# Every job of a unit in a slot of its own on every engine, and the gate and up weights turned in front of the first scan

### Which function is being tuned?

```python
x = x + mamba(layernorm(x))
x = x + ffn(layernorm(x))

def step(s, inp):                        # for every token, head and state
    d_t, u_t, B_t, C_t = inp
    dA = jnp.exp(d_t[..., None] * A)
    s = s * dA + (d_t * u_t)[..., None] * B_t[:, :, None, :]
    y_t = jnp.einsum('bhdn,bhn->bhd', s, C_t)
    return (s, y_t)

def fp4_quant_dequant(x):                # blocks of 16 along the last axis
    scale = jnp.maximum(jnp.max(jnp.abs(xb), axis=-1, keepdims=True) / 6.0, 1e-12)
    idx = jnp.searchsorted(_MID, jnp.abs(xb / scale))
    return (_GRID[idx] * jnp.sign(xb) * scale).reshape(shape)

def ffn(x):                              # fp4_linear rounds both operands
    h = silu(fp4_linear(x, w_gate)) * fp4_linear(x, w_up)
    return fp4_linear(h, w_down)
```

### What does the change do?

Each job has its own line with its own slot, in an order within the step that is new on all five engines; jobs that ran together (the spreading of B two steps ahead, the sums of two pairs, the exponentials six steps ahead) stand alone. The scale of v moves from behind scan 5 to between the product and the scan of step 6, the scale of h from behind scan 11 to behind scan 14. On GpSimd a weigh job no longer comes with every second step. The gate and up weights are turned together after unit -1, directly in front of the first scan, and no longer after units -3 and -2. The jobs themselves are the same. In the cut below, lines that lie between two shown ones (waits, moved helpers) are partly left out.

```diff
-        PLACE_AFTER = {-3: W_GATE, -2: W_UP, 0: W_DOWN}
+        PLACE_AFTER = {-1: (W_GATE, W_UP), 0: (W_DOWN,)}
...
+                if w := due("scan", -4):
+                    decay_of(w, 0)
+                if w := due("scan", -4):
+                    decay_of(w, 2)
...
+                if w := due("scan", 9):
+                    decay_of(w, 9)
...
-                if n % 2 == 0:
-                    w = u if n else u + -1
-                    if w.within(UNITS):
-                        weigh(w, (n - 2) // 2 % PAIRS)
-                if t := due("post", 22):
+                if w := due("scan", 5):
+                    weigh(w, 2)
+                if w := due("scan", 23):
...
+                if t := due("post", 21):
                     pool.tensor_tensor(blocks(v2[:, :]), blocks(v2[:, :]), spread(vs[:, 2, :], DM // BLK),
                                        ALU.mult).then_inc(v_norm, 1)
-                if t := due("post", 26):
+                if w := due("scan", 8):
+                    weigh(w, 3)
+                if t := due("post", 24):
                     pool.tensor_tensor(blocks(v2[:, :]), blocks(v2[:, :]), spread(vs[:, 1, :], DM // BLK),
                                        ALU.mult).then_inc(v_quant, 1)
-                if v := due("pre", 29):
+                if t := due("norm", 6):
+                    rstd(t, mv1, ve1, st1, rs1, xn_done)
+                if v := due("pre", 27):
                     pool.tensor_tensor(du[:, v.mod(2), :], delta[:, v.mod(2), :], uu[:, v.mod(4), :],
                                        ALU.mult).then_inc(du_done, 1)
-                if t := due("norm", 8):
-                    rstd(t, mv1, ve1, st1, rs1, xn_done)
                 if t := due("post", 19):
                     rstd(t, mv2, ve2, st2, rs2, v_done)
-                for slot, k in ((-1, 1), (1, 5), (5, 9), (11, 13)):
-                    if w := due("scan", slot):
-                        drive(w, k)
-                if t := due("post", 51):
+                if w := due("scan", 15):
+                    weigh(w, 5)
+                if t := due("post", 50):
                     pool.tensor_tensor(hb, hb, spread(hs[:, 2, :], INNER // BLK),
                                        ALU.mult).then_inc(h_norm, 1)
-                if t := due("post", 57):
+                if w := due("scan", 2):
+                    drive(w, 5)
+                if w := due("scan", 2):
+                    weigh(w, 0)
+                if w := due("scan", 16):
+                    weigh(w, 6)
+                if t := due("post", 60):
                     pool.tensor_tensor(hb, hb, spread(hs[:, 1, :], INNER // BLK),
                                        ALU.mult).then_inc(h_quant, 1)
+                if w := due("scan", 1):
+                    drive(w, 1)
+                if w := due("scan", 17):
+                    weigh(w, 7)
+                if w := due("scan", 9):
+                    drive(w, 13)
+                if w := due("scan", 4):
+                    drive(w, 9)
+                if w := due("scan", 4):
+                    weigh(w, 1)
+                if w := due("scan", 13):
+                    weigh(w, 4)
...
             def between(b, j, n, due):
+                if t := due("norm", 0):
                     dve.bn_stats(stats1[:, :], xin[:, t.mod(2), :]).then_inc(st1, 1)
+                if t := due("post", 55):
+                    round_up_h(t, 1)
+                if t := due("post", 39):
+                    gated(t, 1)
+                if t := due("post", 24):
                     step_up(bank_b, DM, v2[:, :]).then_inc(v_round, 1)
+                if t := due("post", 55):
+                    round_down_h(t, 1)
+                if t := due("post", 22):
+                    dve.wait_ge(v_scale, t.val(3, 1))
+                    block_scale(vs).then_inc(v_scale, 1)
                 if w := due("scan", 22):
...
             def behind(b, j, n, due):
+                if t := due("post", 16):
                     dve.bn_stats(stats2[:, :], x1[:, t.mod(4), :]).then_inc(st2, 1)
                 if t := due("post", 73):
                     dve.tensor_tensor(ot[:, t.mod(2), :], bank_a[:, 0:DM], x1[:, t.mod(4), :],
                                       ALU.add).then_inc(o_done, 1)
                 if t := due("post", 37):
                     gated(t, 0)
+                if t := due("post", 53):
+                    round_up_h(t, 0)
                 if t := due("post", 21):
                     block_max(v2[:, :], vs).then_inc(v_scale, 1)
+                if t := due("norm", 4):
                     dve.bn_aggr(mv1[:, :], stats1[:, :]).then_inc(st1, 1)
+                if t := due("post", 53):
+                    round_down_h(t, 0)
+                if t := due("post", 45):
                     block_max(hv[t.mod(2)], hs).then_inc(h_scale, 1)
+                if t := due("post", 15):
                     dve.tensor_tensor(x1[:, t.mod(4), :], bank_a[:, 0:DM], xres[:, t.mod(2), :],
                                       ALU.add).then_inc(x1_done, 1)
+                if t := due("post", 22):
                     block_recip(vs).then_inc(v_scale, 1)
+                if t := due("post", 47):
                     block_recip(hs).then_inc(h_scale, 1)
+                if t := due("post", 17):
                     dve.bn_aggr(mv2[:, :], stats2[:, :]).then_inc(st2, 1)
+                if t := due("post", 24):
                     step_down(bank_b, DM, v2[:, :]).then_inc(v_round, 1)
+                if t := due("post", 46):
+                    dve.wait_ge(h_scale, t.val(3, 1))
                     block_scale(hs).then_inc(h_scale, 1)
...
-                g = Ix(b, j * NST + n + 2, TRIP)
-                if g.within(STEPS) and g.val() % NST not in BY_POOL:
-                    spread_b(g.val())
-                for slot, pairs in SUMS.items():
-                    if slot != 19:
-                        if w := due("scan", slot):
-                            sum_up(w, pairs)
                 side(b, u, due)
-                if w := due("scan", 19):
-                    sum_up(w, SUMS[19])
...
+                if w := due("scan", 8):
+                    spread_b(w.val(NST, 11))
+                if w := due("scan", 8):
+                    spread_b(w.val(NST, 12))
...
+                for w in PLACE_AFTER.get(j, ()):
+                    turn(w, j)
```

More of the change, by code:

```diff
@@ L415, in step @@
                 u, due = timetable(b, j, n)
-                if v := due("pre", 18):
-                    wait(sp, xd_evac, v.val(2, 2))
+                if w := due("scan", 8):
+                    spread_c(w, 4)
+                if w := due("scan", -3):
+                    copy_b(w, 5)
+                if w := due("scan", 2):
+                    copy_b(w, 9)
+                if w := due("scan", 2):
+                    spread_c(w, 3)
+                if w := due("scan", 14):
+                    spread_c(w, 7)
@@ new lines, in step @@
+                if w := due("scan", -2):
+                    spread_c(w, 0)
+                if w := due("scan", 10):
+                    spread_c(w, 5)
+                if t := due("post", 79):
+                    sp.wait_ge(o_done, t.val(plus=1))
+                    sp.dma_start(out_tiles[t.val()], ot[:, t.mod(2), :]).then_inc(ot_free[t.mod(2)], 16)
+                if t := due("post", 3):
+                    wait(sp, x1_done, t.val(plus=-1))
+                    sp.dma_start(xres[:, t.mod(2), :], x_tiles[t.val()]).then_inc(ld_res[t.mod(2)], 16)
@@ L435, in step @@
[L435 to L443, removed]
+                if t := due("norm", -17):
+                    wait(sp, xn_done, t.val(plus=-1))
+                    sp.dma_start(xin[:, t.mod(2), :], x_tiles[t.val()]).then_inc(ld_x[t.mod(2)], 16)
@@ L445, in unit @@
+                if w := due("scan", -5):
+                    copy_b(w, 1)
+                if w := due("scan", 11):
+                    spread_c(w, 6)
+                if w := due("scan", 0):
+                    spread_c(w, 1)
+                if w := due("scan", 0):
+                    spread_c(w, 2)
+                if w := due("scan", 5):
+                    copy_b(w, 13)
             def unit(b, j):
@@ L464, in _, with decay_of @@
                               dram.rearrange("(c p) k -> p c k", p=rows)).then_inc(ld_weight[w], 16)
[L466 to L475, removed]
+            def decay_of(w, n):
+                g = w.val(NST, n)
+                if n == 0:
+                    act.wait_ge(delta_done, w.val(plus=1))
+                if n in BY_POOL:
+                    wait(act, scanned, g + 1 - DB_BANKS)
+                    out, done = db[g % DB_BANKS][:, :], decayed_psum
                 else:
-                    i = of_dve(g.val())
+                    i = of_dve(g)
                     if i >= RING:
@@ L480, in decays, with keep_carry @@
                     out, done = decay[:, i % RING, :], decayed
-                act.activation(out, delta[:, gu % 2, :], ACT.Exp,
```

(293 more changed lines are left out.)

414 lines of the change are left out of this document (119 added, 295 removed).

### What did one profiled run look like?

One profiled execution on the slowest core, in us unless ns is written; L12 is line 12 of the kernel. 1 busy time (PEld: TensorE's weight loads), 2 busy tenths in 40 slices (PEclk: granted clock), 3 DMA queues, 4 the chain that ended last, 5 costly groups with the idle time before them and its releaser, 6 DMA issues. The chain is left out here.

```text
span 4467.1 us, 64797 instructions
## 1 busy us (share of the span) xinstructions
PE 4032.4 (90%) x18416; PEld 1950.3 (44%) x18732; DVE 4284.4 (96%) x6316; ACT 3450.3 (77%) x5783; POOL 4043.1 (91%) x2833
## 2 busy tenths in 40 slices
PE   3789999999999999999999999999999999999987
PEld 1234444444444444444444444444444444444435
DVE  6999999999999999999999999999999999999994
ACT  3778878877877878878877877878878777878763
POOL 5999999999999999999999999999999999999983
PEclk8999999999999999999999999999999999999999
DMA  3555555555545555555555545555545555555540
GB/s 90 187 174 177 169 166 177 170 166 176 172 166 176 172 166 176 172 166 175 173 166 174 173 166 174 173 166 174 174 166 173 173 167 172 174 168 170 171 157 21
DMA packets 288969, 739.06 MB, mean 165 GB/s; under 512 B 35686, under 2 KB 87014, under 8 KB 288614
## 3 DMA queue, kind: packets, MB, share of 16 engines
q1 hardware_dynamic: 286912, 732.75, 49.8%
q10 hardware_dynamic: 1702, 2.16, 0.2%
HBM read 709.61 MB, written 25.17 MB: 164 GB/s over the span
## 5 line engine op out<-in xcount | busy, mean ns | idle before, releaser
L684 POOL TENSOR_TENSOR prod<-state,cs 128x1024 f32<-128x1024 f32 x1024 | 2419.2, 2362 | 294.7 <-DVE state L920 286.1
L899 DVE TENSOR_TENSOR db<-db,du 128x512 f32<-128x512 f32 x1536 | 1044.8, 680 | 84.3 <-PE db L973 56.9
L988 PE MATMUL ybank<-prod,ident 64*64 64x512 f32 x4096 | 999.9, 606 | 72.5 <-DVE hh L849 70.7
L481 ACT ACTIVATE decay<-delta,aneg 128x512 f32<-128x512 f32 x1536 | 1049.4, 712 | 3.9 <-DVE state L920 3.8
L988 PE MATMUL cross<-prod,ident 64*64 64x512 f32 x4096 | 999.9, 607 | 0.0
L920 DVE TENSOR_TENSOR_SCAN state<-decay,carry,db 128x512 f32<-128x512 f32 x768 | 958.6, 1255 | 0.0
L920 DVE TENSOR_TENSOR_SCAN state<-decay,db 128x512 f32<-128x512 f32 x768 | 914.5, 1198 | 0.1
L481 ACT ACTIVATE db<-delta,aneg 128x512 f32<-128x512 f32 x512 | 350.6, 685 | 481.7 <-DVE state L920 481.6
L675 POOL TENSOR_TENSOR brow<-brow,du 128x512 f32<-128x512 f32 x512 | 649.6, 1269 | 0.0
L973 PE MATMUL db<-pieces,sel 128*128 128x512 bf16 x1288 | 493.0, 384 | 163.1 <-DVE state L920 161.0
L988 PEld LDWEIGHTS ybank<-prod,ident 64*64 64x64 f32 x4096 | 254.5, 133 | 473.2 <-issue 435.4
(11 more groups left out here) (128 smaller groups left out, 7172.7 us busy)
## 6 DMA issues: line engine op xcount, KB each, us to landing
cs<-c_rows SPq DMA_DIRECT2D x1024, 512.0 KB, 3.7
brow<-b_rows SPq DMA_DIRECT2D x512, 256.0 KB, 3.8
xin<-in_hidden SPq DMA_DIRECT2D x128, 128.0 KB, 4.0
xres<-in_hidden SPq DMA_DIRECT2D x128, 128.0 KB, 4.0
out_x<-ot SPq DMA_DIRECT2D x128, 128.0 KB, 3.8
c_rows<-xdbl SPq DMA_DIRECT2D x128, 32.0 KB, 3.6
b_rows<-xdbl SPq DMA_DIRECT2D x128, 32.0 KB, 3.3
win<-in_win_t SPq DMA_DIRECT2D x1, 1024.0 KB, 10.6
```

The source lines that it names most:

```text
L481: act.activation(out, delta[:, gu % 2, :], ACT.Exp, scale=aneg[:, gu % HEADS, gn:gn + 1]).then_inc(done, 1)
L684: pool.tensor_tensor(prod[:, r, :, :], state[:, 2 * p:2 * p + 2, :], cs[:, c, :, :], ALU.mult).then_inc(weighted, 1)
L899: dve.tensor_tensor(t[:, :], t[:, :], du[:, gu % 2, :], ALU.mult).then_inc(db_done, 1)
L988: last = pe.matmul((ybank, cross)[k][c * Q:(c + 1) * Q, :], ident[rows, rows], prod[rows, p % P_RING, k, :], start=(p == 0), stop=(k == 1 ...
```

### What were the times without the change?

| what | value |
|---|---|
| time, median of 3 runs | 4461.37 us (4460.65 to 4463.33) |
| the profiled execution: time, span | 4469.2 us, 4467.1 us |
| busy share of the span: VectorE, GpSimd, TensorE, ScalarE | 96%, 91%, 90%, 77% |
| 300 to 4300 us, VectorE busy | 295.51 + 1378.09 + 550.99 + 1417.96 + 294.42 us |
| VectorE: start of the first product for a scan | 93.62 us |
| VectorE: a db product, a scan without and with a carry | 680, 1198, 1255 ns |
| GpSimd: weigh, drive | 2362, 1269 ns |
| GpSimd: the two products with h, the two steps of rstd | 1.39, 0.19 and 0.55 us |

### Did it help?

Slower: a run takes 2.9% more time than it did.

| what | before | after |
|---|---|---|
| time, median | 4461.01 us | 4593.31 us (4589.16 to 4597.34) |
| ratio, 95% interval | | 1.0294 (1.0281 to 1.0307) |
| span of the profiled execution | 4467.1 us | 4592.6 us |
| VectorE busy, 300 to 4000 us (of 3700) | 3642.55 us | 3696.80 us |
| first scan starts, last scan ends | 94.5, 4367.2 us | 88.8, 4502.8 us |

The change makes the kernel 132 us slower. The head is 5.6 us shorter and the tail 10.1 us; between the first and the last scan the kernel loses 141.2 us, so the spans differ by 125.5 us.

The account below looks back on a forecast made before the run. VectorE was taken to bound the steady stretch. Scale waits of 1.85 us per unit instead of 0.2, less 0.4 of db waits, gave 1.25 us times 128 units, 160 us: 4620 us, range 4400 to 4690.

Parts of the forecast that it names:

- VectorE bounds the steady stretch: Between 300 and 4,300 us VectorE was said to be busy 3,937 of 4,000 us, with 50 us of named waits.
- A scale ends with the GpSimd job beside it: On VectorE, a scale begun at 2059.43 beside a GpSimd product ended with it; another, in a GpSimd gap, took 0.16 us.
- In their new places the v scale meets GpSimd's weigh 2 and the h scale weigh 6, for 1.1 and 0.75 us: After scans 5 and 14, VectorE's two scales were to meet running GpSimd jobs, losing 1.85 us per unit instead of 0.2.
- Moving jobs can win at most the waits that the profile names for VectorE, 50 us, and the 28 us by which the v scale exceeded the h scale: On VectorE, scans, products and roundings stay the same, capping the gain at 50 us, nearly all before db products, plus 28.
- the sum: Per unit, 1.85 us lost instead of 0.2, less 0.4 of db waits: 1.25 us, times 128 units 160 us.
- The time grows by 160 us, the waits added less the waits won: Over 128 units, scale waits less db waits were to cost 1.25 us each, 160 us in all; slower had chance 0.58.
- Turning both weights ahead of the first scan costs about what it frees, up to 4 us more: At the start, turning both weights directly before the first scan was to cost some 4 us more at the most.
- If the scales fell between GpSimd's jobs, the time would be about 4400 us: Strongest way to the other side: db waits and the vs excess on VectorE vanish, about 4400 us; faster had chance 0.36.

### Why was the prediction right, and which of its steps missed?

The main cause of the measured 132 us is a wait of two small VectorE jobs for GpSimd. The two block scales of a tile (the product with 1/6 and the floor, on 16 and on 44 elements per partition) grew from 0.382 and 0.163 us to 1.383 and 1.069 us, 128 times each: 244 us. It was shown in three ways. With both scales replaced by a reduction of the same size in the same places (which leaves out the product and the floor), the changed kernel took 4319.6 us beside 4467.7 us of the kernel before, where it had been 132 us slower. With the scales left alone and two weigh jobs of GpSimd cut from 1024 to 256 elements, so that GpSimd stood still as the h scale started, that scale took 0.156 us. And with only the scales and their reciprocals moved to the new places, the kernel before rose from 4467.7 to 4724.3 us.

Point by point:

- *VectorE bounds the steady stretch.* Right. From 300 to 4000 us it is busy 3642.6 of 3700 us before the change, 3696.8 after it and 3699.6 with the scales replaced: the time follows the sum of its jobs.
- *A scale ends with the GpSimd job beside it.* Right. In the changed kernel one scale ended at 2065.88 and the weigh jobs beside it at 2065.83, another at 2081.97 and 2081.93; and all of the 244 scales (of 256) that began while GpSimd was at work ended within 0.1 us of the end of a GpSimd job. On such a pair the Trainium skill, on the page "SBUF — State Buffer", section "Who interferes with whom", says that VectorE's second port pair is shared with GpSimd under an exclusive lock for a whole instruction, that a tensor_scalar can need it, and that a tensor_reduce on this chip does not. The runs agree: a reduction took 0.15 us in the middle of one of GpSimd's weigh jobs, which are 2.36 us long, and the tensor_scalar took up to 2.31 us.
- *In their new places the v scale meets GpSimd's weigh 2 and the h scale weigh 6, for 1.1 and 0.75 us.* Right in kind, a little low: against the 0.156 us of an undisturbed h scale, the mean waits are 1.23 and 0.91 us. The forecast thus had 211 us of added waits, and the rows have 244 us.
- *Moving jobs can win at most the waits that the profile names for VectorE, 50 us, and the 28 us by which the v scale exceeded the h scale.* This step failed. The named waits did go, from 50 us to 5, but they were not all that could be won. In the two profiled executions VectorE's idle time over the whole span falls by 83.9 us (182.7 to 98.8), and its jobs other than the scales become 34.8 us shorter, which the sum had held fixed: 118.7 us won where the sum had 51. The same shows without the scales. With them replaced in both kernels, so that the v scale's excess is in neither, the old slots take 4436.7 and the new ones 4319.6 us: 117 us. The spans differ by 114.2 us, of which 99.5 lie between the first and the last scan, 6.8 ahead of it and 8.0 behind it. VectorE's idle time from 300 to 4000 us falls from 57.6 to 0.4 us, where the profile names 46 us of waits; and the same jobs sum to 4221.5 instead of 4255.4 us of busy time. Which of the many moved jobs bring this gain was not taken apart.
- *The time grows by 160 us, the waits added less the waits won.* The sum came out by errors that partly cancel. The spans of the two profiled executions differ by 125.5 us, which is 244.2 lost less 118.7 won (the medians differ by 132); the sum had 211 less 51. The loss was thus 33 us too small and the gain 68 us too small, and that the total came as near as it did is in part luck.
- *Turning both weights ahead of the first scan costs about what it frees, up to 4 us more.* This missed by a few us, in its sign: the first scan starts 5.6 us sooner than before the change, and with the turning put back at 93.0 instead of 88.8 us. In the total time this could not be told from nothing (the changed kernel takes 1.0294 times the time before, with the turning put back 1.0307 times, and the intervals overlap).
- *If the scales fell between GpSimd's jobs, the time would be about 4400 us.* That case did not come; with the scales replaced, so that they do not wait, the time was 4320 us, so that side was 80 us better than said, by the same gain that the sum had too small.

### What carries over to other kernels?

A tiny job on the engine that bounds a kernel can cost as much as the job of the other engine that it meets: when small VectorE jobs are given new places, look in the timeline at what GpSimd runs at that moment, and let such a job fall behind an event for which GpSimd itself waits, or give it a form that does not wait (the reduction here did not, but it leaves out the product with 1/6 and the floor; a form that does all of the scale was not tried). Compare the mean time of equal jobs: here one of 16 elements took more than twice as long as one of 44 before the change, and the difference was a wait in the dress of work. And a schedule is to be judged with such a wait taken out on both sides: here the new slots were 117 us better than the old ones, and the places of two jobs hid it.

### What was not expected of the hardware?

The wait does not show as idle time: VectorE's row rose to 98% busy, and the named waits fell to 4.9 us, while 244 us were lost. Also, equal jobs of VectorE became shorter in other places: the statistics of the norm went from 417 to 367 ns and the db product from 680 to 674 ns, 35 us over all jobs but the scales. The traces tie this to the job in front: the same statistics take 418 ns right behind a db product (122 of 128 before the change) and 362 ns right behind the reciprocal of h (115 of 128 after it). Why the job in front matters was not tried and stays open.
